# Routed experts after linear attention: the tile table built in two parts, eight routed tiles at the seam, all shared units behind the routed ones

**Profiler page.** The page is one execution under the profiler, slowest core; times in us unless marked ns, Lnnn a source line. Parts: engine busy times, 40 slices in busy tenths (PEclk is TensorE's granted clock), DMA queues, the critical chain, the costliest instruction groups (busy, mean ns, idle before and its releaser), DMA issues.

```text
span 555.0 us, 8224 instructions
## 1 busy us (share of the span) xinstructions
PE 475.5 (86%) x2322; PEld 302.3 (54%) x2322; DVE 385.7 (70%) x1219; ACT 264.0 (48%) x498; POOL 355.6 (64%) x383
## 2 busy tenths in 40 slices
PE   2889998999999997859999999999999999998200
PEld 1566776776677776435555555555555555544100
DVE  3256667766777654767677777777676667769786
ACT  3457666666666652503445555555444444333000
POOL 3014788888888877572027777777777777725654
PEclk9799999999999997969999999999999999999555
DMA  8940225221122222156116666666656652153495
GB/s 241 299 66 19 64 92 181 63 64 58 62 64 64 64 80 68 52 203 212 35 43 192 180 188 188 201 187 177 190 165 179 185 157 79 48 169 115 147 320 176
DMA packets 61629, 74.06 MB, mean 133 GB/s; under 512 B 8528, under 2 KB 43728, under 8 KB 61584
## 3 DMA queue, kind: packets, MB, share of 16 engines
q1 hardware_dynamic: 52496, 54.84, 35.0%
q0 software_dynamic: 9088, 18.70, 9.8%
HBM read 42.48 MB, written 30.33 MB: 131 GB/s over the span
## 4 chain that ended last, share of the span: by engine, by line
PE 43%; POOL 30%; issue 13%; DVE 7%; DMA 3%; ACT 2%; POOLq 0%; SPq 0%; DVEq 0%; ACTq 0%
POOL res L735 28%; PE bank L846 8%; PE bank L878 6%; PE bank L920 6%; PE bank L841 4%; PE bank L812 3%; PE bank L862 3%; PE bank L854 3%; PE bank L857 3%; PE bank L905 2%; DVE arena L617 2%; POOL arena L741 2%; PE bank L816 2%; DMA arena<-res 2%; PE bank L939 2%
## 5 line engine op out<-in xcount | busy, mean ns | idle before, releaser
L735 POOL DMA_INDIRECT res<-o_sb,xg_all x156 | 154.0, 987 | 81.5 <-issue 47.3
L729 POOL DMA_INDIRECT disp<-ynb,slot x128 | 129.0, 1008 | 36.7 <-issue 34.9
L920 PE MATMUL bank<-xT,wt 128*128 128x512 f32 x312 | 147.5, 596 | 3.5 <-DMA wt<-wpack 3.4
L920 PEld LDWEIGHTS bank<-xT,wt 128*128 128x128 f32 x312 | 53.3, 190 | 42.6 <-issue 31.6
L920 PE MATMUL bank<-ynT,shared_w 128*128 128x512 f32 x128 | 61.0, 615 | 0.2 <-DVE lin L588 0.2
L708 POOL TENSOR_TENSOR rstd<-ve,minus_half 128x8 f32<-128x8 f32 (+1 forms) x19 | 27.9, 1469 | 44.2 <-DVE nm L453 35.0
L939 PEld LDWEIGHTS bank<-wt,act 128*128 128x128 f32 x312 | 41.0, 192 | 18.7 <-issue 18.7
L741 POOL TENSOR_TENSOR arena<-arena 128x512 f32<-128x512 f32 x16 | 25.0, 1562 | 30.1 <-DVE arena L617 30.1
L939 PE MATMUL bank<-wt,act 128*128 128x128 f32 x312 | 41.1, 275 | 0.0
L385 ACT ACTIVATE glu<-gate_act 128x512 f32<-128x512 f32 x55 | 34.2, 622 | 13.1 <-DVE gate_act L582 13.1
L610 DVE TENSOR_TENSOR o_sb<-bank,wt 128x512 f32<-128x512 f32 x39 | 26.7, 686 | 19.5 <-DMA res<-o_sb,xg_all 19.5
(11 more groups left out here) (145 smaller groups left out, 902.9 us busy)
## 6 DMA issues: line engine op xcount, KB each, us to landing
wt<-wpack SPq DMA_DIRECT2D x39, 386.0 KB, 3.4
xg_all<-disp SPq DMA_DIRECT2D x39, 258.0 KB, 3.0
arena<-res SPq DMA_DIRECT2D x16, 512.0 KB, 4.5
acc<-in_x SPq DMA_DIRECT2D x16, 256.0 KB, 5.3
ynb<-ynb SPq DMA_DIRECT2D x16, 256.0 KB, 2.7
out<-acc SPq DMA_DIRECT2D x16, 256.0 KB, 4.6
res<-o_sb,xg_all POOLq DMA_INDIRECT x156, 3.0
wpack<-in_w_up SPq DMA_DIRECT2D x1, 2304.0 KB, 13.1
```

The costliest lines, as they stand in the source:

```text
L729: pool.indirect_dma_start(out=disp, out_offset=bass.IndirectOffsetOnAxis(ap=slot[:, n, k, c:c + 1], axis=0), in_=ynb[b][:, k, c], in_offse ...
L735: pool.indirect_dma_start(out=res, out_offset=bass.IndirectOffsetOnAxis(ap=xg[j % 8][:, c, D:ROW].bitcast(U32), axis=0), in_=o_sb[j % 3][: ...
L920: pe.matmul(bank[k][:], w[:, k * P:(k + 1) * P], x, start=True, stop=True).then_inc(up_mm, 1)
```

**Timings so far.**

| | before |
|---|---|
| median of 3 runs | 560.29 us (559.63 to 561.36) |
| the profiled execution, its own time | 556.75 us |
| its span | 555.0 us |
| TensorE busy | 475.5 us (86%) |
| VectorE busy | 385.7 us (70%) |
| GpSimd busy | 355.6 us (64%) |
| ScalarE busy | 264.0 us (48%) |

**Computes.**

```python
def swiglu(h):
    g = jnp.minimum(h[..., ::2], 7.0)
    l = jnp.clip(h[..., 1::2], -7.0, 7.0)
    return g * jax.nn.sigmoid(1.702 * g) * (l + 1.0)

# attention
xn = layernorm(x)
q = elu(xn @ Wq.T + bq) + 1;  k = elu(xn @ Wk.T + bk) + 1;  v = xn @ Wv.T + bv
# over chunks of 128 tokens, causal: num = sum_s<=t (q_t.k_s) v_s,  den = sum_s<=t q_t.k_s + 1e-6
x = x + (num / den) @ Wo.T + bo

# mixture of experts
xt = layernorm(x).reshape(-1, D)
scores = softmax(xt @ gate_w.T)
idx = top_k(scores + gate_b, 2)[1]
cw = sum over the two chosen experts of one_hot(idx) * scores at idx
h1 = einsum('td,efd->etf', xt, w1) + b1;  h3 = einsum('td,efd->etf', xt, w3) + b3
y = einsum('etf,edf->etd', swiglu(h1 * h3), w2) + b2
routed = einsum('te,etd->td', cw, y)
shared = swiglu((xt @ sw1.T + sb1) * (xt @ sw3.T + sb3)) @ sw2.T + sb2
out = x + routed + shared
```

**Patch.**

- The table is built in two parts. The first part runs in iteration 14 of the attention loop, from the counts of the first 12 batches, and lists 8 tiles that are surely full; the second part runs after the last batch is routed, and lists the other 31.
- The order of the units becomes: the 39 routed tiles, then all 16 shared units. The first tiles run at the seam, between the pieces of work that route the last two batches.
- The results of a tile go into one of nine buffers instead of three. VectorE copies the numbers of the places out of the tile's rows, and the next load into the rows' buffer waits for the result instead of its scatter.
- The rows that pad the regions (and the spare tiles) are written from a tile of zeros and a tile of numbers: 16 DMAs instead of 8 for the regions, 8 instead of 1 for the spare tiles. They come after the loads of the first 8 tiles' rows and of the first 6 tiles' weights.

```diff
-LEAD = 7
...
+HELD = 4
+FULL = 8
...
+NO = 9
...
-    units = ([("s", n) for n in range(LEAD)] + [("t", j) for j in range(NT)] + [("s", n) for n in range(LEAD, NB)])
...
+    units = [("t", j) for j in range(NT)] + [("s", n) for n in range(NB)]
...
-        o_sb = [sb(f"o_sb{i}", [P, CH, D]) for i in range(3)]
+        o_sb = [sb(f"o_sb{i}", [P, CH, D]) for i in range(NO)]
...
         def scattered_in(j):
-            return 16 * CH * (j // 3 + 1)
+            return 16 * CH * (j // NO + 1)
...
-            for n in range(NB):
+            for n in range(NB - 2):
                 second_copy(n)
                 if n == 3:
-                    sp.wait_ge(spare_ids, 1)
-                    sp.dma_start(disp[NR * REGION:].rearrange("(s p c) d -> p s c d", p=P, c=CH),
-                                 pad[:, 0:NS]).then_inc(spared, 16)
-
-            sp.wait_ge(pad_ids, 1)
-            sp.wait_ge(pad_tab, 1)
-            for e in range(NR):
-                r = sp.value_load(tab_pad[0:1, e:e + 1], min_val=0, max_val=NR * REGION - TOK)
-                sp.dma_start(disp[bass.ds(r, TOK)].rearrange("(p c) d -> p c d", c=CH), pad[:, e]).then_inc(padded, 16)
+                    sp.wait_ge(pad_ids, 1)
+                    spare = disp[NR * REGION:].rearrange("(p q) d -> p q d", p=P)
+                    for i in range(NS):
+                        sp.dma_start(spare[:, i * CH:(i + 1) * CH, 0:D], zeros[:]).then_inc(spared, 16)
+                    sp.dma_start(spare[:, :, D:ROW], pad_id[:, NR:].rearrange("p s c -> p (s c)").unsqueeze(2).bitcast(F32),
+                                 allow_slow_non_contiguous=True).then_inc(spared, 16)
...
             def tokens_in(j):
                 if j >= 8:
-                    sp.wait_ge(scattered[(j - 8) % 3], scattered_in(j - 8))
+                    sp.wait_ge(rows_done, unit_of(j - 8) + 1)
                 r = sp.value_load(tab_row[0:1, j:j + 1], min_val=0, max_val=ROWS - TOK)
-                sp.dma_start(xg[j % 8], disp[bass.ds(r, TOK)].rearrange("(p c) d -> p c d", c=CH)).then_inc(xg_in[j % 8], 16)
+                sp.dma_start(xg[j % 8][:], disp[bass.ds(r, TOK)].rearrange("(p c) d -> p c d", c=CH)).then_inc(xg_in[j % 8], 16)
...
             sp.wait_ge(w_packed, 64)
             sp.wait_ge(tile_tab, 1)
-            for j in range(4):
+            weights_in(0)
+            for n in range(NB - HELD - 3, NB - HELD):
+                sp.wait_ge(sent[n % 3], sent_in(n))
+            for j in range(3):
+                tokens_in(j)
+                weights_in(j + 1)
+            for j in range(3, FULL):
+                tokens_in(j)
+            second_copy(NB - 2)
+            second_copy(NB - 1)
+            for j in range(4, 6):
                 weights_in(j)
+
+            sp.wait_ge(pad_tab, 1)
+            for e in range(NR):
+                r = sp.value_load(tab_pad[0:1, e:e + 1], min_val=0, max_val=NR * REGION - TOK)
+                rows_of = disp[bass.ds(r, TOK)].rearrange("(p c) d -> p c d", c=CH)
+                sp.dma_start(rows_of[:, :, 0:D], zeros[:]).then_inc(padded, 16)
+                sp.dma_start(rows_of[:, :, D:ROW], pad_id[:, e].unsqueeze(2).bitcast(F32),
+                             allow_slow_non_contiguous=True).then_inc(padded, 16)
+            for j in range(6, FULL):
+                weights_in(j)
+            sp.wait_ge(tile_tab, 2)
             for n in range(NB - 3, NB):
                 sp.wait_ge(sent[n % 3], sent_in(n))
-            sp.wait_ge(padded, 16 * NR)
-            for j in range(6):
+            sp.wait_ge(padded, 32 * NR)
+            sp.wait_ge(spared, 16 * (NS + 1))
+            for j in range(FULL, NT):
                 tokens_in(j)
-            for j in range(4, NT):
                 weights_in(j)
-                if j + 2 < NT:
-                    tokens_in(j + 2)
...
-            for j in range(NT - 3, NT):
-                sp.wait_ge(scattered[j % 3], scattered_in(j))
+            for j in range(NT - NO, NT):
+                sp.wait_ge(scattered[j % NO], scattered_in(j))
...
             norm2(NB - 2)
             to_ynT(NB - 2)
+            to_xT(0)
+            route_exp(NB - 2)
             copy_h3(0, 0)
-            route_exp(NB - 2)
+            to_xT(1)
+            copy_h3(0, 1)
+            gelu(0)
+            copy_h3(1, 0)
+            to_xT(2)
             norm2(NB - 1)
-            copy_h3(0, 1)
-            to_ynT(NB - 1)
-            copy_h3(1, 0)
-            route_exp(NB - 1)
-            gelu(0)
             copy_h3(1, 1)
             gelu(1)
-            for u in range(2, NU):
+            copy_h3(2, 0)
+            to_ynT(NB - 1)
+            to_xT(3)
+            copy_h3(2, 1)
+            gelu(2)
+            route_exp(NB - 1)
+            for u in range(3, NU):
                 copy_h3(u, 0)
-                if u + 1 < NU and units[u + 1][0] == "t":
+                if u + 1 < NT:
                     to_xT(u + 1)
                 copy_h3(u, 1)
                 gelu(u)
...
-            def table():
-                filled = base[NB % 2][0:1, :]
+            def table(part):
+
+                filled = base[(NB - HELD * (1 - part)) % 2][0:1, :]
+                regions = region1 if part else region0
+                some = slice(FULL, NT) if part else slice(0, FULL)
+                k = (NT - FULL) if part else FULL
+                done = 11 * part
 
                 def across(small, shape):
                     return small.unsqueeze(2).to_broadcast(shape)
 
-                dve.wait_ge(place_step, 3 * NB)
-                dve.tensor_copy(tab_pad[:], filled).then_inc(pad_tab, 1)
-                dve.tensor_tensor(count[:], filled, region0[:, 0:NR], ALU.subtract).then_inc(tab_step, 1)
-                dve.wait_ge(tab_step, 1)
+                dve.wait_ge(place_step, 3 * (NB - HELD * (1 - part)))
+                if part:
+                    dve.tensor_copy(tab_pad[:], filled).then_inc(pad_tab, 1)
+                dve.scalar_tensor_tensor(count[:], filled, 0.0 if part else -float(TOK - 1), region0[:, 0:NR], ALU.add,
...
+                dve.wait_ge(tab_step, done + 8)
+                dve.reduce_sum(tile_row[:, 0:k], reached_step[:, 0:k], AX_X).then_inc(tab_step, 1)
+                dve.wait_ge(tab_step, done + 9)
+                dve.scalar_tensor_tensor(tab_row[:, some], tile_no[:, 0:k], float(TOK), tile_row[:, 0:k], ALU.mult,
+                                         ALU.add).then_inc(tile_tab, 1)
+                if part == 0:
+
+                    dve.tensor_tensor(upto[:], first[:, 0:NR], tiles[:], ALU.add)
+                    dve.tensor_scalar(below[:], first[:, 0:NR], float(FULL), None, ALU.min).then_inc(tab_step, 1)
+                    dve.wait_ge(tab_step, 10)
+                    dve.scalar_tensor_tensor(taken[:], upto[:], float(FULL), below[:], ALU.min, ALU.subtract).then_inc(tab_step, 1)
+                    dve.wait_ge(tab_step, 11)
+                    dve.scalar_tensor_tensor(region1[:, 0:NR], taken[:], float(TOK), region0[:, 0:NR], ALU.mult, ALU.add)
 
             def bias_of(u, k):
...
                 else:
-                    if i >= 3:
-                        dve.wait_ge(scattered[i % 3], scattered_in(i - 3))
-                    dve.tensor_tensor(o_sb[i % 3][:], got, wt[i % 4][:, W_B2:W_BIAS].unsqueeze(1).to_broadcast([P, CH, D]),
+                    if i >= NO:
+                        dve.wait_ge(scattered[i % NO], scattered_in(i - NO))
+                    dve.tensor_copy(ids_of[:, i % 16], xg[i % 8][:, :, D].bitcast(U32))
+                    dve.tensor_tensor(o_sb[i % NO][:], got, wt[i % 4][:, W_B2:W_BIAS].unsqueeze(1).to_broadcast([P, CH, D]),
                                       ALU.add).then_inc(rows_done, 1)
...
+                if i == NB - HELD + 2:
+                    table(0)
...
             route_choice(NB - 3)
             route_place(NB - 3)
...
             gate(0)
             route_choice(NB - 2)
             linear(0)
+            activate(0)
             route_place(NB - 2)
-            route_logits(NB - 1)
             gate(1)
-            route_choice(NB - 1)
-            route_place(NB - 1)
-            table()
-            activate(0)
             linear(1)
             activate(1)
-            for u in range(2, NU):
+            gate(2)
+            take_rows(0)
+            route_logits(NB - 1)
+            linear(2)
+            activate(2)
+            route_choice(NB - 1)
+            gate(3)
+            take_rows(1)
+            linear(3)
+            activate(3)
+            route_place(NB - 1)
+            table(1)
+            for u in range(4, NU):
                 gate(u)
                 take_rows(u - 2)
                 linear(u)
...
                 for c in range(CH):
                     pool.indirect_dma_start(out=res,
-                                            out_offset=bass.IndirectOffsetOnAxis(ap=xg[j % 8][:, c, D:ROW].bitcast(U32), axis=0),
```

(111 more changed lines are left out.)

**Outcome.** Change in run time: +1.9%.

| | before | after |
|---|---|---|
| median | 559.96 us (557.51 to 561.36) | 570.25 us (569.13 to 571.71) |
| the profiled execution, its own time | 556.75 us | 570.83 us |
| its span | 555.0 us | 569.1 us |

The changed kernel is slower: the ratio is 1.019, with a 95% interval of 1.0146 to 1.0234, some 10 us. The two profiled executions lie 14 us apart, more than the medians, and 1.8 us of that are there before anything has changed: the first norm of the second batch comes later, and the profiles of three variants of the changed kernel, shown further on, reach it within 0.6 us of that of before. So differences of 1 to 2 us between single profiles are left alone here.

What follows compares the result with a forecast made beforehand. The routed phase looked bound by GpSimd's scatters, but TensorE, almost without a gap at about the same pace, was taken to set the end. 4 + 5 - 2 - 3 = 4 us less gave 556 us, range 545 to 568.

Steps and rivals of the forecast that it cites:

- The end moves only as far as TensorE's last unit moves: Routed phase: scatters start about 30 us earlier, but the end moves only with TensorE's last unit, so not by 30 us.
- The gaps at the seam are filled: At 230 to 250 us TensorE idles 5.13 and 2.37 us; filling this gains 4 us at the fifth unit.
- less 2 us for the first part of the table: In the attention loop: building the table's first part there delays attention by about 2 us.
- Nine buffers and the end of the wait of the first weighing: Removing small stalls on the scatters and the first weighing's wait until 494.27 us gains 5 us.
- The pads stall TensorE for about 3 us: At the seam: 8 pad transfers become 16 smaller ones ahead of tile 6's weights, costing about 3 us of stall.
- the strongest way to the other side: Small pad pieces hold up tile 6's weights and tile 8's tokens for 15 us instead of 3, giving 568 us.

**Why the prediction was wrong.**

The main cause is the padding. The changed kernel took 570.25 us against 559.96; with the padding put back into whole rows (8 transfers at the seam instead of 16, one instead of 8 for the spare tiles), it took 557.18 us. That one part costs 13.1 us, more than the whole loss of 10.3. The forecast was a gain of 4 us: 4 at the seam and 5 by the buffers, less 2 for the first part of the table and 3 for the padding.

Point by point, in the order of the prediction's sum:

- *The end moves only as far as TensorE's last unit moves, not by the 30 us by which the scatters start earlier.* Right. The scatters started 20 us earlier (267.35 instead of 287.66 us) and ended at about 473 us, and the kernel was slower all the same: TensorE's last product starts at 528.35 us instead of 516.42, and some 40 us of weighing and storing follow in both kernels. From 480 to 500 us GpSimd has nothing to do at all.
- *The gaps at the seam are filled, for 4 us at the fifth unit, less 2 us for the first part of the table.* The net was nearly right, its terms weren't. The fifth unit started 3.3 us earlier (253.90 instead of 257.22 us in the timeline). But with the first part of the table added alone to the kernel before, that kernel took 564.65 us, 4.7 us more. So the tiles between the routing of the last two batches gave more than 4 us, if the two effects simply add up: the good net is luck, since both terms were too small and their errors nearly cancel. What was left out is TensorE's clock: VectorE's 3.3 us at the table (from 202.44 to 205.71 us in the chain of waits after) became a wait of TensorE of 2.32 us, and the granted clock fell, to 0.65 in 208 to 212 us and 0.50 (1.2 GHz) in 212 to 216 (us; PE, PEld, DVE, ACT, POOL busy; PEclk, DMA share, GB/s):

```profile
208.00:212.00 4.00, 4.00 (x23) 2.76 (x22) 1.98 (x9) 0.00 (x0) 1.57 (x2) 0.65 0.65 174
212.00:216.00 4.00, 4.00 (x21) 4.00 (x20) 1.26 (x5) 0.44 (x1) 2.29 (x3) 0.50 0.94 290
```

  The numerators of the last batch but one are computed there. Before, they ran at 1.00, and only those of the last batch, behind a wait of 3.08 us, at half. In the chain of waits before:

```profile
206.12 1.77 PE bank L846 x14
```

  and after, in the same view:

```profile
202.54 0.29 DVE full L583
202.85 0.28 DVE tiles L585
...
205.56 0.15 DVE region L617
...
207.88 0.19 PE bank L929
...
211.36 3.31 PE bank L905 x14
```

  The same 14 products take 3.31 us instead of 1.77, behind VectorE's chain and the wait that ended with it; that the table is the cause is shown by the kernel that has nothing else new.
- *Nine buffers and the end of the wait of the first weighing are worth 5 us.* About right in size, but not measured against the kernel before: with three buffers in the changed kernel the time was 576.33 us, so six buffers are worth 6.1 us there. In the kernel before TensorE was idle for 3.8 us in all from 300 to 500 us, at full clock, and the first weighing's wait is in that; in the changed kernel it was not idle from 300 to 520. TensorE took 4.77 us per tile with nine (from 292.19 to 296.96 us in the chain of waits), less than the four scatters of a tile take (204.4 us from the first scatter to the last, over 39 tiles, 5.2 us).
- *The pads stall TensorE for about 3 us.* This is the step that failed. The mechanism was the one named, and a stall of 15 us, for a time of 568 us, was named too, as the strongest way to the other side; but the sum went by 3 us. TensorE waited 19.52 us for the weights of tile 6. Even with whole rows in 8 transfers it waited 6.27 us for them, twice the forecast. The rows at hand pointed to far more than 3 us: 8 transfers in 8.73 us are 1.09 us each, so 16 are some 17 us on the queue, all of it ahead of the weights; I had sized the stall without that sum. In fact each region kept SyncE for 2.56 us (257.56 to 278.05 us, over 8), where a region in one transfer of whole rows takes 1.19 us (257.04 to 266.58), and the weights landed 7.00 us after their issue instead of 4.63. The DMA times of the two kernels at that place (operation, count, KB each, median us to landing), with pieces and with whole rows:

```profile
disp<-zeros SPq DMA_DIRECT2D x8, 256.0 KB, 6.3
wt<-wpack SPq DMA_DIRECT2D x2, 386.0 KB, 7.1
...
disp<-pad_id SPq DMA_DIRECT2D x8, 2.0 KB, 7.0
```

```profile
disp<-pad SPq DMA_DIRECT2D x8, 258.0 KB, 3.2
wt<-wpack SPq DMA_DIRECT2D x3, 386.0 KB, 4.6
```

  Two causes are in this, and whole rows in 16 transfers tell them apart: the wait for the weights is then 14.12 us, between 6.27 (8 transfers of whole rows) and 19.52 (16 in pieces). Against the kernel before, the times were 0.9938, 1.0112 and 1.019. So some two thirds are the number of transfers on one queue, and a third the small pieces (59% and 41% by the waits). The interval of the middle ratio, 1.0055 to 1.0168, is wide, so the split is rough; that the number has a large part in it is shown by the wait and by the issue, which took 9.5, 18.2 and 20.5 us in the three. That the pads sit ahead of the weights is not the cause by itself: with the weights of tiles 6 and 7 issued between the pads the time stayed at 570.52 us, because tile 8's rows wait for the same padding, 13.57 us, until the last piece has landed.

The forecast's sum with measured sizes: 3.3 us gained at the fifth unit, with the table's price already in it, and 6.1 us by the buffers, less 19.5 us of stall, is a loss of 10.1 us; the measured loss was 10.3. That it comes so near is partly luck. The buffers were sized in the changed kernel, the profile after starts 1.8 us late, and the half clock behind the stall is in no term: the first four products of tile 6 took 3.78 us, where 1.88 is usual. That the terms add up without touching each other was not tried.

On the pieces, the Trainium skill says ("DMA: Bandwidth & Descriptors", section "Specifications") that a DMA reaches its line rate only with pieces of 512 bytes or more, and does read-modify-write below. The trace agrees in direction: the 2 KB of numbers, in pieces of 4 bytes, took 7.0 us to land, and from 260 to 280 us the DMA engines were busy throughout at 133 to 135 GB/s, where whole rows made 238 GB/s at a share of 0.77. How much of it is the 4 bytes and how much the 512, no run here separates.

**What to carry to other kernels.**

A transfer that is cut in two costs nearly twice on the queue that issues it (2.27 us instead of 1.19 per region here), and what stands behind it there pays; count the transfers between an engine that will run dry and the load that it needs, with the measured time of one. When work is pulled ahead into an earlier loop, look at what the engines there lose: a few microseconds on VectorE became a wait of TensorE, and at the clock that followed the next products took nearly twice as long (3.31 us instead of 1.77). Moving a load ahead of what holds it up gains nothing where the next step needs that very thing: with the weights of two tiles issued between the pads the kernel took 570.52 us, as without.

**What the runs showed of the hardware that was not expected.**

- SyncE issues a transfer slower when it is cut: 0.33 us for a region of 128 partitions in whole rows, 0.48 us for 64 of these partitions, 0.54 us for the pieces of 512 or 4 bytes. With the register load and the gaps a region took 1.19, 2.27 and 2.56 us.
- 2 KB in pieces of 4 bytes took no less time from issue to landing than the 256 KB in pieces of 512 bytes issued just before: 7.0 and 6.3 us in the median.
- SyncE's load of one table entry took 0.65 us in the median with 16 transfers in pieces, 0.48 us with 16 in whole rows and 0.35 us with 8, for the same instruction.
- TensorE's clock fell after a wait of 2.32 us that it had not had there before, and was at 0.50 from 212 to 216 us, while products ran back to back.
